# A gated cross-attention and mixture-of-experts block on one core: the values' eviction moves from VectorE to ScalarE, their biases go into the output's bias

## The chip, the cores and the metric

The kernel runs on one core of one Trainium2 chip. The metric is the device time of one execution in microseconds. The time before is the median of three runs.

## The reference

Sixteen sequences ("images" below) x of 512 x 256, each with a context of 1601 x 128, go through a gated attention block and a gated mixture of experts. Cut to what matters here, with 16 heads of 16 columns:

```python
h = layernorm(x)
q, k, v = heads(h @ Wq + bq), heads(h @ Wk + bk), heads(h @ Wv + bv)
y  = softmax(causal(q @ k.T / 4)) @ v
qc, kc, vc = heads(h @ Wcq + bcq), heads(ctx @ Wck + bck), heads(ctx @ Wcv + bcv)
y += softmax(qc @ kc.T / 4) @ vc
x = x + tanh(g_xattn) * (y @ Wp + bp)
x = x + tanh(g_ffn) * moe(layernorm(x))     # 32 experts, top 4, and one shared expert
```

Each row of a softmax sums to one. So a bias that is added to every row of v comes out of the attention unchanged, and (bv + bcv) @ Wp may be added to bp instead.

## The kernel before, in words

Attention is one program in five kinds of part: P, the first stage, which prepares the first image; F, M and L, the scores, exponentials and weighted sums of the images (F the first, M fourteen times, L the last); X, what is left of the last image. The experts follow, then a merge. Each engine runs its own program and waits on semaphores.

In F, M and L an image has 68 key tiles in two halves of the heads (ch 0 and 1), and each tile has two half steps. In a half step TensorE makes the scores of two heads (L594), then "items" that the tables at L165 to L191 deal to it, and once a tile the weighted sums of the tile before (L618, into the bank "outs"). ScalarE takes the exponentials of the scores (L809), then its share of the same items; VectorE does its share, that of some kinds a half step later (its function `second`). Items are: the splits of queries and keys into three bf16 pieces ("split": ScalarE L856, VectorE L1106 and L1109, GpSimd L1289), row maxima of the scores of a later group ("own" L696 to L701, "cross" L676, "rest" L685, reduced by VectorE at L1012), the values ("value"), the output projection, the router and so on.

Results of scores and items lie in a ring of seven PSUM banks, `pm`, which are claimed in the order of the program; a claim waits until the bank's last reader is done (`claim`, `take`).

A value item is one bank: four tiles of 128 context rows by 128 columns of v (L667), one tile of the last 65 rows, or the four tiles of the image's own rows (L658). There are five for each half of the heads: those of ch 0 for the next image stand late in an image's table, those of ch 1 early (`PLACED`, "value0" and "value1"). VectorE evicts a bank in `second` with one addition a tile (L1122): it adds the bias, which two loads spread over all partitions (bvb, bcvb, L1510 and L1511), and writes vt, whose heads lie 17 columns apart, with a column of ones that the start sets (L1180).

P is a list of items in the order of L196: transposes, the splits of ch 0, "stack" for groups 0 and 1, the values of ch 0, the maxima of group 0, their "whole" and "shift", the splits of ch 1. A "stack" loads pieces that the splits have stored; in P SP issues one half of its DMAs and ScalarE the other (`stack_loads`, L551), and after the last of them ScalarE issues sixteen DMAs that set rows of ones (`rows_of_ones`, L826 and L828). After P VectorE scales bp by the gate (L1188); TensorE, ScalarE and GpSimd wait for that (semaphore setup, 4) before F.

Of the kernel before, what the change touches and what calls it, by code (L numbers as in the profile page):

```python
# [11 lines left out]
ALU = mybir.AluOpType  # L12
# [79 lines left out]
T, C, TC, CC, H, D = 512, 256, 1601, 128, 16, 16  # L92
# [3 lines left out]
VE = D + 1  # L96
# [24 lines left out]
def max_items(g):  # L121

    out = [("own", g, pair, qt) for pair in range(2) for qt in range(NQ)]
    costs = [0.7 + 0.3 * qt for pair in range(2) for qt in range(NQ)]
    for pair in range(2):
        out += [("cross", g, pair, qt, part) for qt in range(NQ) for part in range(3)] + [("rest", g, pair)]
        costs += [1.2] * (3 * NQ) + [0.8]
    return out, costs
# [13 lines left out]
def split_items(ch):  # L142
    return [("split", ch, kind) for kind in KINDS]
# [49 lines left out]
def plan(kind):  # L193

    if kind == "P":
        return [[x] for x in [("trans", "ln1", kc) for kc in range(KC)] + split_items(0) + stack_items(0) + stack_items(1) + value_items(0)  # L196
                + max_items(0)[0] + [("whole", 0), ("shift", 0)] + split_items(1)]
    if kind == "X":
# [65 lines left out]
def sums_at(kind, n):  # L264
# [4 lines left out]
BANKS = {"trans": 1, "split": 1, "value": 1, "own": 2, "cross": 2, "rest": 2, "shift": 1, "outproj": 1, "router": 1,  # L269
         "hidden": 2, "shared": 1, "rank": 1, "spread": 2, "table": 1}  # L270

# [42 lines left out]
def build_attention(nc, B, x, ctx_t, w, scr, stacks, wall, table):  # L314
# [8 lines left out]
    with ExitStack() as ctx:  # L323
        def sb(name, shape, dt=F32):
            return ctx.enter_context(nc.sbuf_tensor(name, shape, dt))
# [12 lines left out]
        bcol = sb("bcol", [128, 4, 2])  # L338
        bvb = sb("bvb", [128, C])
        bcvb = sb("bcvb", [128, C])  # L340
        bpt = sb("bpt", [128, C])
# [105 lines left out]

        tagged = event("tagged", M=5, L=5, X=5)
        setup = event("setup", P=4)

# [113 lines left out]
        def pe_program(eng):  # L564
# [58 lines left out]
            def item(part, it):  # L623
# [121 lines left out]
                elif what == "spread":  # L745
                    for i in range(2):
                        dst = take(part, it, i)
                        pe.wait_ge(copied, part, 0)
                        eng.matmul(dst[64:128, :], sel[:, :], oc[:, i, :], start=True, stop=True).then_inc(ring.sem, 1)
                elif what == "table":  # L750
                    dst = take(part, it)
# [46 lines left out]
        def act_program(eng):  # L798
# [31 lines left out]
            def item(part, it):  # L830
# [15 lines left out]
                elif what == "split":  # L846
# [4 lines left out]
                    if part.fin:  # L851
                        full(act, part, ("shared", NQ - 1))
                        if ch == 1:
                            act.wait_ge(scattered, part, 16)
                        act.wait_ge(routed, part, 40 * ch)
                    eng.activation(split[piece % 2][:, at:at + n], pm[:, bank_of(part, it), 0:n], ACT.Identity,  # L856
                                     bias=bcol[:, i, ch:ch + 1]).then_inc(top.sem, 1)
                elif what == "shift":
                    g = it[1]
# [44 lines left out]
            act.wait_ge(loaded, start, LOADS)  # L904
            act.wait_ge(consts, start, CONSTS)
            run(start)
            act.wait_ge(late_in, start, LATE)
# [10 lines left out]
        def dve_program(eng):  # L918
# [72 lines left out]
            def item(part, it):  # L991
# [77 lines left out]
                elif what == "table":  # L1069
                    tables(part)  # L1070
                    full(dve, part, it)
                    eng.tensor_copy(tabt[0:2 * NC2, :], pm[0:2 * NC2, bank_of(part, it), 0:128]).then_inc(free_of(part, it), 1)
                elif what == "rank":
                    full(dve, part, it)
# [22 lines left out]
            def second(part, it):  # L1097
# [12 lines left out]
                elif what == "shift":  # L1110
                    dve.wait_ge(row0, part, shift_no(part, it[1]))
                    eng.scalar_tensor_tensor(out=mr[:, 1, :], in0=pm[0:32, bank_of(part, it), 0:128], scalar=-1.0, in1=mr[:, 0, :],
                                             op0=ALU.mult, op1=ALU.subtract).then_inc(free_of(part, it), 1)
                elif what == "value":
                    ch, k0, nk = it[1:]
                    full(dve, part, it)
                    dve.wait_ge(summed, part, 0 if ch else SLOTS // 2 if part.kind != "P" else 0)
                    cs = slice(128 * ch, 128 * ch + 128)
                    n = REST if k0 + nk == NCT and nk == 1 else 128
                    src = pm[0:n, bank_of(part, it), :]  # L1120
                    for i in range(nk):
                        op = eng.tensor_tensor(  # L1122
                            vt[ch][0:n, VW * (k0 + i):VW * (k0 + i + 1)].rearrange("p (h e) -> p h e", e=VE)[:, :, 0:D],
                            src[:, 128 * i:128 * i + 128].rearrange("p (h d) -> p h d", d=D),
                            (bvb if k0 >= NCT else bcvb)[0:n, cs].rearrange("p (h d) -> p h d", d=D), ALU.add)
                        if i == nk - 1:
                            op.then_inc(free_of(part, it), 1)
                elif what == "outproj":
# [56 lines left out]
            run(start)  # L1185
            dve.wait_ge(late_in, start, LATE)
            dve.wait_ge(gated, start, 1)
            eng.tensor_scalar(bpt[:, :], bpt[:, :], gates[:, 0:1], None, ALU.mult).then_inc(setup.sem, 1)  # L1188
            dve.wait_ge(setup, start, 4)
# [191 lines left out]
        def sp_program(eng):  # L1381
# [127 lines left out]
            eng.dma_start(wv[:, :, :], blocks("Wv")).then_inc(loaded.sem, 16)  # L1509
            eng.dma_start(bvb[:, :], w["bv"].partition_broadcast(128)).then_inc(loaded.sem, 16)  # L1510
            eng.dma_start(bcvb[:, :], w["bcv"].partition_broadcast(128)).then_inc(loaded.sem, 16)  # L1511
            for dst, n in ((ws1, "Ws1"), (ws3, "Ws3"), (ws2, "Ws2"), (wg, "Wg"), (wp, "Wp")):
# [390 lines left out]
```

## Time and profile before

| | us |
|---|---|
| median of three runs | 4459.09 (4450.23 to 4461.11) |
| the profiled execution, its own time | 4467.55 |
| its span, from the first instruction to the last | 4465.5 |
| first stage, until TensorE's first score | 105.1 |
| an image (F, M and L: 16 of them) | some 227 each |
| merge at the end | 4333 to 4465 |

Shares and durations below are of the profiled execution, whose own time is 8.5 us over the median. PE is TensorE's matmuls, PEld its weight loads, DVE VectorE, ACT ScalarE, POOL GpSimd; a q behind the name is the engine's sequencer, which issues DMAs. PEclk is the granted share of TensorE's clock, 1.00 for 2.4 GHz and 0.50 for 1.2. A row of the timeline gives start and duration in us, line, operation, tiles, how many instructions are merged, and in brackets the idle time before it and what ended it.

### The profile page before, as it was taken

Reading aid. Unit: us, or ns where it says so; the run is one execution under the profiler, and the core shown is the slowest. Engines: PE = TensorE matmul, PEld = TensorE weight load, DVE = VectorE, ACT = ScalarE, POOL = GpSimd, SP = SyncE. Lnnn points to the kernel's source line nnn. Section 1 sums busy time; section 2 is a strip of 40 time slices with the busy share of each in tenths; the row PEclk is TensorE's granted clock in tenths of the full one; section 3 lists DMA queues with packets and bytes.
Section 4 is the critical chain, followed back from the end, with each engine's and each line's share of the span. In section 5 each row is a group of like instructions: output and inputs, shape, how many; then the busy total and the mean of one; then the engine's idle time right before and its main releaser. Section 6 shows DMA issues by size and latency. Waiting matters only on the chain. (4 is left out here: it accounts for less than half of the span.)

```text
span 4465.5 us, 88822 instructions
## 1 busy us (share of the span) xinstructions
PE 4077.6 (91%) x30693; PEld 1723.0 (39%) x30693; DVE 3692.4 (83%) x8301; ACT 2662.2 (60%) x5523; POOL 1461.9 (33%) x2171
## 2 busy tenths in 40 slices
PE   5999999999999999999999999999999994999960
PEld 2333333333333333333333333333333322788850
DVE  6888889898989898989898989898989863677765
ACT  1666666665767666666666666666666662555530
POOL 1122323232323232323232323232323323566640
PEclk7999999999999999999999999999999997999985
DMA  5243434344444443434343434344444345555558
GB/s 135 80 100 98 125 96 124 93 123 99 118 105 118 105 118 91 120 93 125 96 116 100 122 100 122 99 121 100 119 104 115 103 119 172 168 168 171 170 179 376
DMA packets 347837, 558.88 MB, mean 125 GB/s; under 512 B 85396, under 2 KB 175108, under 8 KB 345408
## 3 DMA queue, kind: packets, MB, share of 16 engines
q1 hardware_dynamic: 283536, 400.18, 33.2%
q0 software_dynamic: 57008, 113.16, 9.0%
q10 hardware_dynamic: 6912, 40.56, 2.3%
q8 instruction: 226, 3.70, 0.4%
q14 instruction: 155, 1.27, 0.1%
HBM read 310.87 MB, written 223.63 MB: 120 GB/s over the span
## 5 line engine op out<-in xcount | busy, mean ns | idle before, releaser
L809 ACT ACTIVATE prob<-ring 128x512 f32<-128x512 f32 (+3 forms) x4352 | 2120.1, 564 | 979.0 <-PE ring L594 969.1
L1012 DVE TENSOR_REDUCE pmx<-ring 128x1 f32<-128x512 f32 (+1 forms) x3328 | 1983.5, 660 | 147.2 <-PE ring L676 133.6
L594 PE MATMUL ring<-stacks 64*128 64x512 bf16 (+1 forms) x8704 | 1250.0, 366 | 52.0 <-issue 32.3
L618 PE MATMUL outs<-prob,vt 128*32 128x512 f32 x8704 | 1089.5, 573 | 15.0 <-POOL prob L1219 14.2
L594 PEld LDWEIGHTS ring<-stacks 64*128 64x128 bf16 (+1 forms) x8704 | 323.2, 95 | 1113.1 <-issue 563.8
L676 PE MATMUL ring<-stacks 64*128 64x512 bf16 x3072 | 627.7, 387 | 17.8 <-DVE pmx L1012 8.8
L1289 POOL TENSOR_TENSOR split<-rest,split 128x512 bf16<-128x512 f32 (+1 forms) x224 | 218.7, 976 | 916.1 <-DVE split L1109 914.0
L1012 DVE TENSOR_REDUCE mc<-ring 128x1 f32<-128x128 f32 (+3 forms) x1024 | 428.8, 481 | 58.8 <-PE ring L701 58.3
L1762 POOL DMA_INDIRECT scratch_sums<-e_yo,e_tok x320 | 310.0, 969 | 214.3 <-DVE e_yo L1728 137.7
L676 PEld LDWEIGHTS ring<-stacks 64*128 64x128 bf16 x3072 | 189.0, 95 | 377.4 <-DVE pmx L1012 109.4
L1219 POOL TENSOR_SCALAR_AFFINE_SELECT prob<-prob 128x512 f32<-128x512 f32 x256 | 166.6, 651 | 485.8 <-ACT prob L809 484.1
L1619 PE MATMUL e_ph<-e_xt,e_we 128*128 128x256 f32 x1280 | 318.0, 391 | 4.7 <-ACT e_xt L1655 1.4
L618 PEld LDWEIGHTS outs<-prob,vt 128*32 128x32 f32 x8704 | 172.5, 109 | 375.2 <-issue 255.7
L1278 POOL DMA_INDIRECT scratch_slots<-split,rows x256 | 252.9, 988 | 93.4 <-issue 68.5
L856 ACT ACTIVATE split<-ring,bcol 128x512 bf16<-128x512 f32 (+1 forms) x224 | 142.4, 637 | 220.2 <-PE ring L645 155.2
L1619 PEld LDWEIGHTS e_ph<-e_xt,e_we 128*128 128x128 f32 x1280 | 231.1, 190 | 72.8 <-ACT e_xt L1655 42.4
L1106 DVE SCALAR_TENSOR_TENSOR rest<-ring,bcol,split 128x512 f32<-128x512 f32 (+1 forms) x224 | 152.2, 679 | 88.7 <-ACT split L856 88.7
L1664 ACT COPY e_we<-stacks 128x768 f32 x160 | 133.2, 832 | 126.0 <-issue 93.2
L696 PE MATMUL ring<-stacks 64*128 64x128 bf16 (+3 forms) x1024 | 155.3, 307 | 39.7 <-DMA stacks<-scratch_parts 13.1
L1628 PE MATMUL e_py<-e_we,e_act 128*128 128x256 f32 x640 | 164.7, 380 | 0.5 <-DVE e_act L1701 0.5
L1697 DVE SCALAR_TENSOR_TENSOR e_sl<-e_th,e_ph 128x256 f32<-128x256 f32 x160 | 67.4, 421 | 114.5 <-ACT e_th L1673 114.5
L1122 DVE TENSOR_TENSOR vt<-ring,bcvb 128x128 f32<-128x128 f32 (+1 forms) x416 | 92.8, 281 | 57.6 <-PE ring L667 57.3
(181 smaller groups left out, 3945.1 us busy)
## 6 DMA issues: line engine op xcount, KB each, us to landing
stacks<-scratch_parts SPq DMA_DIRECT2D x1512, 64.0 KB, 3.3
stacks<-scratch_parts SPq DMA_DIRECT2D x756, 68.1 KB, 2.8
scratch_parts<-split SPq DMA_DIRECT2D x64, 768.0 KB, 3.9
e_xin<-scratch_slots SPq DMA_DIRECT2D x160, 272.0 KB, 3.0
scratch_sums<-zero SPq DMA_DIRECT2D x64, 512.0 KB, 4.1
m_four<-scratch_sums ACTq DMA_DIRECT2D x16, 2048.0 KB, 37.3
scratch_parts<-split SPq DMA_DIRECT2D x32, 816.8 KB, 4.5
num<-oc POOLq DMA_DIRECT2D x256, 64.0 KB
```

What stands on the lines that cost most here:

```text
L594: mm = eng.matmul(dst[0:m, q0:T], kst[g][step][on, pair, k0:k0 + m], qst[g][step][on, pair, qc + q0:qc + T], start=step == 0, stop=step == 1)
L618: mm = eng.matmul(po[32 * j:32 * j + 32, q0:T], vt[ch][0:m, VW * vi + VE * hl:VW * vi + VE * hl + 32], prob[0:m, n % 2, j, q0:T], start=kt ...
L676: eng.matmul(dst, qst[g][0][on, pair, 128 * qt:128 * qt + 128], kst[g][0][on, pair, T + 512 * of:T + 512 * of + 512], start=True, stop=Tru ...
L696: eng.matmul(dsts[side][:, 0:n], qst[g][0][on, pair, T + 128 * qt:T + n], kst[g][0][on, pair, 0:n], start=True, stop=False)
L809: eng.activation(prob[0:m, n % 2, j, q0:T], pm[0:m, PLANS[part.kind].bank[i], q0:T], ACT.Exp, scale=SCALE).then_inc(exped.sem, 1)
L1012: eng.tensor_reduce(dst, src, AX.X, ALU.max).then_inc(free_of(part, it, side), 1)
L1219: eng.affine_select(out=prob[:, n % 2, :, q0:q0 + 128], in_=prob[:, n % 2, :, q0:q0 + 128], compare_op=ALU.is_ge, fill=0.0, base=0, patter ...
L1278: eng.indirect_dma_start(scr["slots"], bass.IndirectOffsetOnAxis(ap=rows[:, NQ * k + q:NQ * k + q + 1].bitcast(U32), axis=0), xs[:, ROW * ...
L1289: eng.tensor_tensor(last, rest[:, no % 2, 0:n], mid, ALU.subtract).then_inc(low.sem, 1)
L1619: op = eng.matmul(phd[i][:, m, :], we[g % UW][:, c0:c0 + H], xt[i][:, kc, :], start=kc == 0, stop=kc == KC - 1)
L1628: op = eng.matmul(py[i][:, q, :], act[i][:, 128 * q:128 * q + 128], we[g % UW][:, 2 * KC * H:], start=True, stop=True)
L1762: eng.indirect_dma_start(scr["sums"], bass.IndirectOffsetOnAxis(ap=tok[u][:, q:q + 1].bitcast(U32), axis=0), yo[g % UO][:, q, :], None).th ...
```

## The change

ScalarE evicts a bank of values with one copy (`eng.copy`, a branch "value" of its items, so in the half step itself and not in the one after); VectorE's branch goes. The two biases are loaded as columns (bvcol). At the end of P a new item "biases" adds them on VectorE, multiplies the sum, broadcast over 128 columns, with Wp on TensorE, and adds the product to bpt before bpt is scaled. ScalarE waits at its start until vt is set to ones.

```diff
-                + max_items(0)[0] + [("whole", 0), ("shift", 0)] + split_items(1)]
+                + max_items(0)[0] + [("whole", 0), ("shift", 0)] + split_items(1) + [("biases",)]]
...
+                elif what == "biases":
+                    dst = take(part, it)
+                    pe.wait_ge(late_in, part, LATE)
+                    pe.wait_ge(summed_bias, part, 1)
+                    for ch in range(2):
+                        mm = eng.matmul(dst[:, 0:C], bvs[:, ch:ch + 1].broadcast_to([128, 128]), wp[:, ch, :], start=ch == 0, stop=ch == 1)
+                        if ch == 1:
+                            mm.then_inc(ring.sem, 1)
...
+                elif what == "value":
+                    ch, k0, nk = it[1:]
+                    full(act, part, it)
+                    act.wait_ge(summed, part, 0 if ch or part.kind == "P" else SLOTS // 2)
+                    n = REST if k0 + nk == NCT and nk == 1 else 128
+                    eng.copy(vt[ch][0:n, VW * k0:VW * (k0 + nk)].rearrange("p (k h e) -> p k h e", h=8, e=VE)[:, :, :, 0:D],
+                             pm[0:n, bank_of(part, it), 0:128 * nk].rearrange("p (k h d) -> p k h d", h=8, d=D)
+                             ).then_inc(free_of(part, it), 1)
...
+            act.wait_ge(setup, start, 2)
             run(start)
...
+                elif what == "biases":
+                    dve.wait_ge(late_in, part, LATE)
+                    dve.wait_ge(gated, part, 1)
+                    eng.tensor_tensor(bvs[:, :], bvcol[:, 0, :], bvcol[:, 1, :], ALU.add).then_inc(summed_bias.sem, 1)
+                    full(dve, part, it)
+                    eng.tensor_tensor(bpt[:, :], bpt[:, :], pm[:, bank_of(part, it), 0:C], ALU.add).then_inc(free_of(part, it), 1)
+                    read(dve, part, it)
+                    eng.tensor_scalar(bpt[:, :], bpt[:, :], gates[:, 0:1], None, ALU.mult).then_inc(setup.sem, 1)
...
-                elif what == "value":
-                    ch, k0, nk = it[1:]
-                    full(dve, part, it)
-                    dve.wait_ge(summed, part, 0 if ch else SLOTS // 2 if part.kind != "P" else 0)
...
-                    for i in range(nk):
-                        op = eng.tensor_tensor(
-                            vt[ch][0:n, VW * (k0 + i):VW * (k0 + i + 1)].rearrange("p (h e) -> p h e", e=VE)[:, :, 0:D],
-                            src[:, 128 * i:128 * i + 128].rearrange("p (h d) -> p h d", d=D),
-                            (bvb if k0 >= NCT else bcvb)[0:n, cs].rearrange("p (h d) -> p h d", d=D), ALU.add)
...
-            dve.wait_ge(late_in, start, LATE)
-            dve.wait_ge(gated, start, 1)
-            eng.tensor_scalar(bpt[:, :], bpt[:, :], gates[:, 0:1], None, ALU.mult).then_inc(setup.sem, 1)
...
-            eng.dma_start(bvb[:, :], w["bv"].partition_broadcast(128)).then_inc(loaded.sem, 16)
-            eng.dma_start(bcvb[:, :], w["bcv"].partition_broadcast(128)).then_inc(loaded.sem, 16)
+            for i, n in enumerate(("bv", "bcv")):
+                eng.dma_start(bvcol[:, i, :], w[n].rearrange("(c p) -> p c", p=128), allow_slow_non_contiguous=True
+                              ).then_inc(loaded.sem, 16)
```

Two places show the order of the work. The first is ScalarE's queue in P of the kernel before, from the splits of ch 0 to the first shift; L551 and L826 with L828 are the stack loads and the rows of ones (the pair of ones comes eight times).

```order
L856 ACTIVATE split<-ring,bcol 128x65
L551 DMA stacks<-scratch_parts 16x2x1024 x12
L551 DMA stacks<-scratch_parts 16x2x1089 x6
...
L826 DMA stacks<-ones 2x33x128
L828 DMA stacks<-ones 2x4
L863 ACTIVATE mr<-ring 32x128
```

The same stretch of the changed kernel (its lines have other numbers):

```order
L865 ACTIVATE split<-ring,bcol 128x65
L552 DMA stacks<-scratch_parts 16x2x1024 x12
L552 DMA stacks<-scratch_parts 16x2x1089 x6
...
L835 DMA stacks<-ones 2x33x128
L837 DMA stacks<-ones 2x4
L872 COPY vt<-ring 128x32x16 x3
L872 COPY vt<-ring 65x8x16
L872 COPY vt<-ring 128x32x16
L880 ACTIVATE mr<-ring 32x128
```

The five copies of vt stand behind the stack loads and the rows of ones. The second place is VectorE's queue at the end of P of the changed kernel, between the last split and the first maxima of F:

```order
L1135 CAST split<-rest 128x65
L1094 TENSOR_TENSOR bvs<-bvcol 128x2
L1096 TENSOR_TENSOR bpt<-bpt,ring 128x256
L1098 TENSOR_SCALAR bpt<-bpt,gates 128x256
L1030 TENSOR_REDUCE mc<-ring 128x1 x16
```

Before, the cast was followed by the scaling of bpt alone; the two additions are new, with two matmuls of TensorE between them.

## Rows read from the trace of the kernel before

**Rows 1.** The page: busy us (share of the span) and instructions.
```profile
PE 4077.6 (91%) x30693; PEld 1723.0 (39%) x30693; DVE 3692.4 (83%) x8301; ACT 2662.2 (60%) x5523; POOL 1461.9 (33%) x2171
```
**Rows 2.** Windows start:end: us, busy PE, PEld, DVE, ACT, POOL, PEclk, DMA, GB/s.
```profile
0.00:105.00 105.00, 60.49 (x203) 23.58 (x203) 66.39 (x133) 11.39 (x20) 20.61 (x54) 0.73 0.50 130
50.00:86.00 36.00, 30.46 (x98) 6.73 (x92) 35.77 (x66) 0.00 (x0) 0.00 (x0) 0.50 0.43 81
103.00:109.00 6.00, 3.88 (x35) 2.55 (x36) 3.73 (x10) 2.17 (x4) 1.69 (x3) 0.50 0.51 168
...
1458.00:1685.00 227.00, 219.97 (x1758) 80.75 (x1758) 200.92 (x433) 147.88 (x305) 71.98 (x114) 0.98 0.42 109
```
**Rows 3.** Groups by line: out<-in, count, busy us, mean ns, idle before.
```profile
L1122 DVE TENSOR_TENSOR vt<-ring,bcvb 128x128 f32<-128x128 f32 (+1 forms) x416 | 92.8, 281 | 57.6 <-PE ring L667 57.3
...
L819 ACT COPY oc<-outs 128x512 f32<-128x512 f32 x128 | 77.0, 602 | 5.6 <-PE outs L618 5.0
...
L715 PE MATMUL ring<-wp,yg 128*128 128x256 f32 x256 | 65.5, 399 | 8.3 <-DVE yg L1068 8.2
...
L1122 DVE TENSOR_TENSOR vt<-ring,bvb 128x128 f32<-128x128 f32 x128 | 28.1, 282 | 5.8 <-PE ring L658 5.8
```
**Rows 4.** Timeline of the start: the second clear of vt, ScalarE's first copy.
```profile
16.16 2.00 DVE L1180 MEMSET vt<- 128x2328 f32 x1 [0.43 <-issue]
17.09 0.59 ACT L845 COPY xt<-ring 128x512 f32<-128x512 f32 x1 [9.76 <-PE ring L630]
```
**Rows 5.** Timeline of the first stage, from the stack loads to the first score.
```profile
33.66 19.62 ACTq L551 DMA_DIRECT2D stacks<-scratch_parts  x34
...
36.60 2.65 DVE L1122 TENSOR_TENSOR vt<-ring,bcvb 128x128 f32<-128x128 f32 x13
...
39.18 0.87 DVE L1122 TENSOR_TENSOR vt<-ring,bvb 128x128 f32<-128x128 f32 x4
...
49.03 0.40 PE L696 MATMUL ring<-stacks 64*128 64x256 bf16 x2
...
49.25 6.46 DVE L1012 TENSOR_REDUCE mc<-ring 128x1 f32<-128x128 f32 x16 [9.21 <-PE ring L701]
...
55.63 30.14 DVE L1012 TENSOR_REDUCE pmx<-ring 128x1 f32<-128x512 f32 x52
...
67.00 0.60 ACTq L828 DMA_DIRECT2D stacks<-ones  x1
...
104.69 0.34 DVE L1188 TENSOR_SCALAR bpt<-bpt,gates 128x256 f32<-128x256 f32 x1
...
105.12 1.04 PE L594 MATMUL ring<-stacks 64*128 64x512 bf16 x4 [7.64 <-issue]
```
**Rows 6.** Timeline of one image, after the last value bank of ch 1.
```profile
1482.49 0.87 DVE L1122 TENSOR_TENSOR vt<-ring,bvb 128x128 f32<-128x128 f32 x4
...
1483.28 3.67 DVE L1012 TENSOR_REDUCE pmx<-ring 128x1 f32<-128x512 f32 x6
...
1484.19 0.61 PE L594 MATMUL ring<-stacks 64*128 64x512 bf16 x4
...
1484.86 0.96 PE L594 MATMUL ring<-stacks 64*128 64x512 bf16 x4
1485.21 0.11 PEld L594 LDWEIGHTS ring<-stacks 64*128 64x128 bf16 x3 [0.47 <-DVE pmx L1012]
```
**Rows 7.** Timeline of the same image: a value item of ch 1, one of ch 0.
```profile
1467.68 3.28 ACT L809 ACTIVATE prob<-ring 128x512 f32<-128x512 f32 x6 [0.76 <-PE ring L594]
...
1618.52 3.15 ACT L809 ACTIVATE prob<-ring 65x512 f32<-65x512 f32 x6 [2.31 <-PE ring L594]
...
1620.05 0.88 DVE L1122 TENSOR_TENSOR vt<-ring,bcvb 128x128 f32<-128x128 f32 x4 [0.38 <-PE ring L667]
...
1621.61 0.59 ACT L819 COPY oc<-outs 128x512 f32<-128x512 f32 x1
...
1622.54 1.06 PE L618 MATMUL outs<-prob,vt 128*32 128x512 f32 x8
```

More of the change, by code:

```diff
@@ L269 @@
 BANKS = {"trans": 1, "split": 1, "value": 1, "own": 2, "cross": 2, "rest": 2, "shift": 1, "outproj": 1, "router": 1,
-         "hidden": 2, "shared": 1, "rank": 1, "spread": 2, "table": 1}
+         "hidden": 2, "shared": 1, "rank": 1, "spread": 2, "table": 1, "biases": 1}
 PLACES = (((0, 2), (11, 16)), ((2, 5), (16, 21)), ((5, 8), (21, 27)), ((8, 11), (27, 32)))
@@ L338, in build_attention @@
         bcol = sb("bcol", [128, 4, 2])
-        bvb = sb("bvb", [128, C])
-        bcvb = sb("bcvb", [128, C])
+        bvcol = sb("bvcol", [128, 2, 2])
+        bvs = sb("bvs", [128, 2])
         bpt = sb("bpt", [128, C])
@@ L448, in build_attention @@
         tagged = event("tagged", M=5, L=5, X=5)
+        summed_bias = event("summed_bias", P=1)
         setup = event("setup", P=4)
@@ L1113, in second @@
                                              op0=ALU.mult, op1=ALU.subtract).then_inc(free_of(part, it), 1)
-                elif what == "value":
-                    ch, k0, nk = it[1:]
-                    full(dve, part, it)
-                    dve.wait_ge(summed, part, 0 if ch else SLOTS // 2 if part.kind != "P" else 0)
-                    cs = slice(128 * ch, 128 * ch + 128)
-                    n = REST if k0 + nk == NCT and nk == 1 else 128
-                    src = pm[0:n, bank_of(part, it), :]
-                    for i in range(nk):
-                        op = eng.tensor_tensor(
-                            vt[ch][0:n, VW * (k0 + i):VW * (k0 + i + 1)].rearrange("p (h e) -> p h e", e=VE)[:, :, 0:D],
-                            src[:, 128 * i:128 * i + 128].rearrange("p (h d) -> p h d", d=D),
-                            (bvb if k0 >= NCT else bcvb)[0:n, cs].rearrange("p (h d) -> p h d", d=D), ALU.add)
-                        if i == nk - 1:
-                            op.then_inc(free_of(part, it), 1)
                 elif what == "outproj":
```

## The prediction

> **What bounds the kernel now.** I read the page first, then the windows, the groups by line, the waits, and last the timeline at three places. The page [rows 1] gives TensorE 91% of the span, VectorE 83%, ScalarE 60%. Such shares are means over unlike stretches, so the windows [rows 2] come next. In the stretch of one image (1458 to 1685 us) TensorE is busy 220 of 227 us at a granted clock of 0.98, VectorE 201, ScalarE 148. VectorE is close behind TensorE, but behind. In the first stage (0 to 105 us) TensorE is busy for 60 us only; from 50 to 86 us VectorE is busy 35.8 of 36.0 and ScalarE not at all. That stretch is one unbroken chain on VectorE, and nothing of the second stage runs before it ends. So there are two questions: what the moved work is worth in the stages of the images, and what it does to the first stage.
>
> The work that moves is small [rows 3]: 416 and 128 additions on VectorE, 92.8 + 28.1 = 120.9 us busy.
>
> **The change part by part, first stage.** The order of ScalarE's queue is the point. The copies stand behind the item "stack" of the first stage, that is behind 36 + 16 DMA issues.
>
> (a) *Start.* ScalarE now waits for both clears of vt ahead of its first copy. That copy began at 17.09 us; the second clear ends at 16.16 + 2.00 = 18.16 us [rows 4]. So the chain from ScalarE on (splits, their stores, the DMA issues) moves by 1.07 us. Bounds: 0, if a later load hides it, and 1.07. The two bias loads become small ones in the form of the four beside them; they come early in SP's queue and I cost them at nothing, since the clear of vt ends after the transposes could start anyway.
>
> (b) *Copies behind the DMA issues.* ScalarE issues its stack loads, the last 34 of them from 33.66 us for 19.62 us, and then the sixteen rows of ones; the last issue ends at 67.00 + 0.60 = 67.60 us [rows 5]. Before, VectorE evicted all five value banks from 36.60 us on, in the shadow of those DMAs. Now the first copy starts at 67.60 + 1.07 = 68.7 us. Who waits: the values hold five of the ring's seven banks. The first maximum ("own") finds the two others free, but the second, at 49.03 us before [rows 5], takes the banks of the first and second value items. Two copies of a whole bank at 0.602 us each (the nearest row: the copy of 128x512 out of PSUM at L819 [rows 3]) free them at 69.9 us. The second "own" starts there and not at 49.03: **+20.8 us**. Behind it VectorE's chain is the same as before, 6.46 us of short maxima and 30.14 us of long ones without a gap [rows 5], and the end of the stage hangs on it; nothing absorbs the delay. Bounds: 19.6 (no delay at the start, copies at no more than 0.54) to 21.2 (copies slower through the strided output).
>
> (c) *The biases.* The last row of VectorE's chain in the stage is the scaling of bpt at 104.69 us (0.34 us), and TensorE's first score starts right behind it at 105.12 [rows 5]. The change puts in front of it an addition of two columns, two matmuls of 128x256 and an addition of 128x256 out of PSUM. A matmul of that form takes 0.40 us at the full clock [rows 3]; from 103 to 109 us the granted clock is 0.50 [rows 2], so 0.80. Sum 2 x 0.80 + 2 x 0.34 = **+2.3 us** (the small addition at the price of the large one, which pays for the hand-overs). Bounds: 1.1 and 3.5.
>
> **The stages of the images.** Each image has ten value items, five for each half of the heads.
>
> (d) *VectorE.* It loses about 117 us of work here (120.9 less the 3.5 us of the first stage [rows 5]). What that is worth is decided where TensorE waits for VectorE just after an eviction. In one image I find one such place. At 1482.49 us VectorE evicts the last value bank (0.87 us) and goes straight on to six maxima; at 1485.21 us a score's load waits 0.47 us for one of these [rows 6]. TensorE's array stands still for about 0.35 us of it (its four matmuls take 0.96 us in place of 0.61). Without the eviction the maxima come early enough. Sixteen such halves give **-5.6 us**. At the other places VectorE waits for TensorE soon after the eviction, so that its early end is only a longer wait. Bounds: 0 and -117.
>
> (e) *ScalarE.* It gains ten copies an image of 0.6 us (two shorter). In most places they land in a pause: behind a value item TensorE goes on to the next scores, and ScalarE stands idle until these are there, 0.76 us up to 1467.68 for instance [rows 7]. A copy of 0.6 us fits there. One place has no pause: from 1618.52 us ScalarE works through six exponentials (3.15 us) and the copy of the outputs at 1621.61; the bank of values is full at 1620.05, where VectorE starts on it [rows 7]. The copy now falls between the exponentials, the outputs' copy ends at 1622.2 + 0.6 = 1622.8 plus the hand-over, and the weighted sums that wait for it start at about 1622.9 in place of 1622.54 [rows 7]: 0.35 us, in fifteen images **+5.3 us**. Bounds: 0, and 0.35 at each of the ten places, +55.
>
> **Sum.** 20.8 + 2.3 - 5.6 + 5.3 = +22.8 us. The profiled execution took 4467.55 us, so 4490 for such a one; it lies 8.5 us over the median of 4459.09, to which I add the same: **4482 us**.
>
> **A rule that speaks the other way.** VectorE is 83% busy and ScalarE 60% [rows 1]. The Trainium skill (Perfetto Trace Analysis, section "Optimizing Scalar/DVE Operations") says that when VectorE is saturated, handing some of its work to ScalarE may make sense. By that rule the images' stages would get shorter, which is the first rival; against it stands that TensorE is busier than VectorE [rows 2].
>
> **The rivals.**
> 1. *VectorE sets the pace* (faster). Place: the stretches in which it has no idle time in an image. If the 220 of 227 us of TensorE [rows 2] are largely waiting that counts as busy, 117 us of relief come back in part. It decides from 22.8 us on, a fifth of the 117; at a half, the time is 4482 - 58 = 4424 us. For it: VectorE is busy 201 of 227 us [rows 2]. Against it: even at the one place where TensorE waits for VectorE behind an eviction, 0.87 us of eviction cost it 0.35 [rows 6]. Chance 0.17.
> 2. *ScalarE delays more than one place an image.* If half of the ten places lose 0.35 us rather than one, that is 4 x 0.35 x 16 = 22 us more: 4504 us. For it: at two places exponentials run in rows of six. Against it: the pause of 0.76 us ahead of one of these rows [rows 7]. Chance 0.13.
> 3. *The first stage does not wait.* If a queue's compute instructions could overtake its DMA issues, or the second "own" found other banks, (b) would fall to nothing, and (a) and (c) leave +3: 4462 us. Against it: ScalarE's queue has its stores, issues and activations in the program's order. Chance 0.08.
>
> The forecast itself has 0.62.
>
> **How the numbers follow.** About 0.3%, 13 us, is what a measurement of this kernel can tell from no change: under 4445.7 is faster, over 4472.5 slower. Slower: the forecast, the second rival, little else, less a tenth of the forecast's own spread: 0.73. Same: the third rival and a first rival that only pays back the first stage: 0.15. Faster: the first rival from 2.3 us an image on: 0.12. For the range: the forecast's own bounds are 4475 to 4490; (d) at 2.6 us an image gives 4440 and (e) at twice the second rival's surplus, less the spread of (b), 4508. I take 4440 to 4508.
>
> **What would show it.** Right: in the profile after, the first copy of vt on ScalarE near 69 us, behind the last issue of the ones; TensorE's second "own" near 70 us; the long maxima ending near 106.5 us; the first score near 128 us; then an image every 224 to 229 us as before. Wrong: a first score near 108 us (third rival), or images shorter by over 1.5 us each (first rival), or exponentials that wait behind copies and images longer by over 1 us (second rival).

## The result, and the profile after

The changed kernel takes 4490.56 us (median of seven runs, 4478.48 to 4497.06) against 4459.09 for the kernel before (seven runs): ratio 1.0072, 95% interval 1.0055 to 1.009. It is slower, by some 32 us where 23 were forecast. Its profiled execution took 4497.06 us (span 4494.6), 29.5 over that of before.

The page of the changed kernel, busy time of each engine, and two windows, of the hole in the first stage and of one image (columns as in [rows 2]):

```profile
PE 4078.1 (91%) x30697; PEld 1726.6 (38%) x30697; DVE 3585.9 (80%) x7759; ACT 2731.0 (61%) x5683; POOL 1462.0 (33%) x2171
```

```profile
52.00:82.00 30.00, 5.68 (x48) 2.79 (x48) 6.11 (x16) 2.20 (x5) 0.00 (x0) 0.50 0.65 105
...
1494.00:1721.00 227.00, 219.83 (x1758) 80.79 (x1758) 194.51 (x400) 152.11 (x315) 72.01 (x114) 0.98 0.42 109
```

VectorE lost 106.5 us of work and ScalarE gained 68.8, as the change says (the additions' rows alone were 120.9 us and the copies' are 83.1; a row overlaps its neighbours on the engine). TensorE's part of an image did not move: 219.8 of 227 us after, 220.0 before [rows 2]. What moved is the first stage. Where VectorE was busy for 35.8 of 36 us before [rows 2], it now works 6.1 us out of 30 and waits.

The same timeline of the first stage after, from ScalarE's first copy to the first score (against [rows 4, 5]):

```profile
18.36 1.07 ACT L854 COPY xt<-ring 128x512 f32<-128x512 f32 x2 [11.14 <-DVE vt L1192]
...
34.91 19.34 ACTq L552 DMA_DIRECT2D stacks<-scratch_parts  x34
54.28 1.33 ACTq L835 DMA_DIRECT2D stacks<-ones  x1
...
57.02 1.88 ACTq L837 DMA_DIRECT2D stacks<-ones  x1
...
59.64 4.44 ACTq L837 DMA_DIRECT2D stacks<-ones  x1
64.11 0.82 ACTq L835 DMA_DIRECT2D stacks<-ones  x1
64.97 3.67 ACTq L837 DMA_DIRECT2D stacks<-ones  x1
...
73.75 0.59 ACTq L837 DMA_DIRECT2D stacks<-ones  x1
74.39 2.20 ACT L872 COPY vt<-ring 128x512 f32<-128x512 f32 x5 [39.68 <-issue]
```

```profile
75.61 0.40 PE L697 MATMUL ring<-stacks 64*128 64x256 bf16 x2 [23.85 <-ACT vt L872]
...
76.17 6.14 DVE L1030 TENSOR_REDUCE mc<-ring 128x1 f32<-128x256 f32 x14 [23.89 <-PE ring L702]
82.24 30.14 DVE L1030 TENSOR_REDUCE pmx<-ring 128x1 f32<-128x512 f32 x52
...
130.44 0.15 DVE L1094 TENSOR_TENSOR bvs<-bvcol 128x2 f32<-128x2 f32 x1
130.73 2.04 PE L756 MATMUL ring<-wp,bvs 128*128 128x256 f32 x4 [7.28 <-DVE bvs L1094]
132.81 0.42 DVE L1096 TENSOR_TENSOR bpt<-bpt,ring 128x256 f32<-128x256 f32 x1 [2.23 <-PE ring L756]
133.27 0.35 DVE L1098 TENSOR_SCALAR bpt<-bpt,gates 128x256 f32<-128x256 f32 x1
133.68 1.03 PE L595 MATMUL ring<-stacks 64*128 64x512 bf16 x4 [0.90 <-DVE bpt L1098]
```

Read from the bottom. The first score is at 133.68 in place of 105.12: **+28.56 us, nearly all of the profiled executions' difference of 29.5**. It waits for bpt, which the biases' chain delays. Ahead of that the long maxima (L1030, 52 in 30.14 us) begin at 82.24 in place of 55.63: +26.6. They follow the short ones, which waited 23.89 us for TensorE, which waited 23.85 us for ScalarE's copies of vt. These begin at 74.39, at once behind the last issue of the ones. Ahead of it all ScalarE's first copy waits for VectorE's clear of vt: 18.36 in place of 17.09.

In the images the two places that the prediction named are these. Behind the last value bank of ch 1:

```profile
1517.94 0.59 ACT L872 COPY vt<-ring 128x512 f32<-128x512 f32 x1 [1.91 <-PE ring L659]
...
1518.69 3.68 DVE L1030 TENSOR_REDUCE pmx<-ring 128x1 f32<-128x512 f32 x6 [0.51 <-PE ring L677]
...
1520.47 0.77 PE L595 MATMUL ring<-stacks 64*128 64x512 bf16 x4
1520.63 0.11 PEld L595 LDWEIGHTS ring<-stacks 64*128 64x128 bf16 x3 [0.28 <-DVE pmx L1030]
```

The maxima no longer have an eviction ahead of them, and yet TensorE's load still waits 0.28 us for one (0.47 before [rows 6]): VectorE now stands idle for 0.51 us until TensorE delivers. And at the first bank of ch 0:

```profile
1655.82 0.59 ACT L872 COPY vt<-ring 128x512 f32<-128x512 f32 x1
...
1656.29 1.11 ACT L818 ACTIVATE prob<-ring 128x512 f32<-128x512 f32 x2
...
1657.26 0.61 ACT L828 COPY oc<-outs 128x512 f32<-128x512 f32 x1
...
1657.47 0.64 POOL L1228 TENSOR_SCALAR_AFFINE_SELECT prob<-prob 128x512 f32<-128x512 f32 x1 [11.90 <-ACT prob L818]
...
1658.16 1.06 PE L619 MATMUL outs<-prob,vt 128*32 128x512 f32 x8 [0.17 <-POOL prob L1228]
```

The copy lies between the exponentials. The last of these end later, GpSimd's causal mask of them with them, and the weighted sums wait for the mask.

### The profile page after: what moved, and what is told of

Same layout as the page of the kernel before. It is cut to its first block and busy times, and to the rows that moved or that the text cites. A ratio compares the mean times of both kernels' runs of the same rounds, so it can differ in the third digit from the quotient of the medians.

```text
span 4494.6 us, 88434 instructions
## 1 busy us (share of the span) xinstructions
PE 4078.1 (91%) x30697; PEld 1726.6 (38%) x30697; DVE 3585.9 (80%) x7759; ACT 2731.0 (61%) x5683; POOL 1462.0 (33%) x2171
## 3 DMA queue, kind: packets, MB, share of 16 engines
q14 instruction: 152, 1.25, 0.1%
## 5 line engine op out<-in xcount | busy, mean ns | idle before, releaser
L1030 DVE TENSOR_REDUCE pmx<-ring 128x1 f32<-128x512 f32 (+1 forms) x3328 | 1983.7, 660 | 293.5 <-PE ring L677 273.6
L1030 DVE TENSOR_REDUCE mc<-ring 128x1 f32<-128x128 f32 (+3 forms) x1024 | 428.8, 481 | 106.6 <-PE ring L702 106.1
L872 ACT COPY vt<-ring 128x512 f32<-128x512 f32 (+1 forms) x160 | 83.1, 522 | 120.9 <-PE ring L659 46.5
```

The source lines that it names most:

```text
L1030: eng.tensor_reduce(dst, src, AX.X, ALU.max).then_inc(free_of(part, it, side), 1)
```

## The experiments

Times are ratios to the kernel before, run beside each; "first image" is by how much the scores of the first image, from its thirteenth tile on, come later than in the profile of before (a delay of the first stage shifts the whole image: +28.56 at the first score of the changed kernel and +28.57 at the later ones).

**The first stage: where the copies stand.** Two kernels move the five copies in ScalarE's queue. In the first the value items stand between the two groups of stack loads:

```diff
-[...] + stack_items(0) + stack_items(1) + value_items(0)
+[...] + stack_items(0) + value_items(0) + stack_items(1)
```

> The changed kernel with one list reordered: in the first stage the five value items stand between the two groups of stack loads, so ScalarE's copies stand behind 18 DMA issues and not behind 52. Theory (the copies wait in ScalarE's queue, and the second 'own' waits for their banks): copies near 45 us, the second 'own' back within 2 us of 50.4 us, the first score at 109 us in place of 133.7 (before: 105.1), the time 24 us under the changed kernel, some 4 us over the kernel before. Rival (the first stage is longer because its transfers are slower, whatever the order): copies early, but the second 'own' still past 65 us, the first score past 122 us, the time within 8 us of the changed kernel's. Rival (the images lose on ScalarE): the first score early, but the images longer than before, the time over 4480.

Measured: 1.0018 (1.0002 to 1.0034), 4464.87 us. The copies begin at 45.95 us, the short maxima stay one unbroken group, and the first score is at 110.00:

```profile
52.20 6.46 DVE L1030 TENSOR_REDUCE mc<-ring 128x1 f32<-128x128 f32 x16 [14.16 <-PE ring L702]
58.58 30.14 DVE L1030 TENSOR_REDUCE pmx<-ring 128x1 f32<-128x512 f32 x52
```

Moving the value items ahead of half of the loads gives back 24 of the 32 us. In the second kernel only the ones go behind the copies:

```diff
                     stack_loads(eng, act, part, it, (1,))
-                    if it == stack_items(1)[-1]:
-                        rows_of_ones()
...
+                    if part.kind == "P" and it == value_items(0)[-1]:
+                        rows_of_ones()
```

> The changed kernel with the sixteen DMAs that set the rows of ones issued behind the value copies and not ahead of them; the 36 stack loads stay ahead. It splits the delay. Theory: copies at 54.5 us (the end of the last stack load's issue), the second 'own' near 55.5 us in place of 75.7, the first score near 113.5 us, 20 us earlier than in the changed kernel, the time near 4470. Rival (the delay hangs on the stack loads, not on the ones): the first score past 125 us.

Measured, one execution: 4475.77 us. The copies begin at 54.36, the second group of short maxima at 56.15 (after 5.13 us of waiting), the first score is at 113.22. So each of the two rows of issues in front of the copies has its part: in these executions the ones some 20 us, the stack loads of group 1 some 3.

**What the term of 20.8 us missed.** In the changed kernel's profile the last issue ended at 74.34, not at 67.60 + 1.07. Three runs ask why. First the same kernel again:

> The changed kernel once more, for a second profile. If the length of the issues is the execution's own: the last issue of the ones ends anywhere between 67 and 76 us. If it belongs to the program: within 1 us of 74.3. In both cases the first value copy starts at once behind it, the second own 1.8 us after the first copy, and the first score 59.3 us after the first copy (133.68 - 74.39).

```profile
59.66 1.85 ACTq L837 DMA_DIRECT2D stacks<-ones  x1
...
66.91 0.59 ACTq L837 DMA_DIRECT2D stacks<-ones  x1
67.55 2.20 ACT L872 COPY vt<-ring 128x512 f32<-128x512 f32 x5 [33.16 <-issue]
```

Measured: last issue 67.50, first copy 67.55, second group of short maxima 69.33, first score 126.69, which is the 59.1 us behind the first copy. The 7 us between the two executions are the length of a few issues: the executions differ, not the program. (All the same this one took 4489.9 us.)

Then the store of zeros, which SyncE issues at 57.6 us, was moved to the end of the stage:

```diff
-                elif what == "whole":
+                elif what == "biases" or what == "whole" and part.kind != "P":
```

> The changed kernel, with SyncE's store of zeros in the first stage (512 KB, issued at 57.6 us, while ScalarE issues the rows of ones) issued at the end of the stage instead. Theory A (the long issues of the ones, 1.9 to 4.4 us against 0.6, come from this store's traffic): no issue over 1 us from the second on, the last ends near 65.6 us in place of 74.3, first copy of the values near 65.7, second own near 67.5, first score near 125, time about 4482, 8 us under the changed kernel. Theory B (they come from the stack loads ahead of them in the queues): long issues of 2 us and more stay, the last ends at 70 us or later, first score 129 to 134.

Measured: 1.0069 (1.0045 to 1.0093), 4487.45 us. Theory A falls: without that store one issue takes 5.42 us.

```profile
57.74 1.87 ACTq L837 DMA_DIRECT2D stacks<-ones  x1
...
60.35 5.42 ACTq L837 DMA_DIRECT2D stacks<-ones  x1
...
71.52 2.20 ACT L872 COPY vt<-ring 128x512 f32<-128x512 f32 x5 [38.24 <-issue]
```

Last, the ones were issued ahead of the stack loads:

```diff
+                    if it == stack_items(0)[0]:
+                        rows_of_ones()
                     stack_loads(eng, act, part, it, (1,))
-                    if it == stack_items(1)[-1]:
-                        rows_of_ones()
```

> The changed kernel with the sixteen rows of ones issued ahead of ScalarE's 36 stack loads in place of behind them. The store of zeros was ruled out as what lengthens some of these issues to between 1.9 and 5.4 us. Theory B (transfers of the stack loads ahead of them in the queue hold them up): all sixteen take 0.6 to 0.7 us apart from the first, and end 11 us after they begin, near 45.5; the 34 stack loads behind them then take 19.6 us as before or longer; the last issue ends near 65 us, the first copy right behind it, the first score near 125 (first copy + 59.3). Theory C (the small rows of ones themselves are slow to issue): issues of 2 us and more are among the sixteen here too, and the last issue ends at 70 us or later. In both cases the value copies still stand behind all 52 issues: a first score under 115 us would speak against the explanation of the first stage as a whole.

```profile
40.42 1.47 ACTq L837 DMA_DIRECT2D stacks<-ones  x1
...
45.97 17.43 ACTq L552 DMA_DIRECT2D stacks<-scratch_parts  x36
63.44 2.20 ACT L872 COPY vt<-ring 128x512 f32<-128x512 f32 x5 [29.04 <-issue]
```

Measured: 1.005 (1.0029 to 1.0071), 4477.67 us. The sixteen end at 45.93, none over 1.5 us; the loads behind them take 17.43 us, less than the 19.6 or more that were expected; the first copy is at 63.44 and the first score at 122.77, 59.3 behind it. Theory B's forecast came out, in one execution: ahead of the loads no issue of the ones is long, and behind them each of the twelve other profiles has one of 1.85 to 5.42 us. But the order is not all that changed, as windows of the changed kernel (its longest issue, then the time behind the last long one) and of the kernel with the ones first show:

```profile
59.64:64.08 4.44, 0.00 (x0) 0.00 (x0) 0.00 (x0) 0.00 (x0) 0.00 (x0) 0.50 1.09 159
69.00:74.00 5.00, 0.00 (x0) 0.00 (x0) 0.00 (x0) 0.00 (x0) 0.00 (x0) 0.50 0.15 36
```

```profile
39.00:42.00 3.00, 0.00 (x0) 0.00 (x0) 0.00 (x0) 0.00 (x0) 0.00 (x0) 0.50 0.89 304
42.00:46.00 4.00, 0.00 (x0) 0.00 (x0) 0.00 (x0) 0.00 (x0) 0.00 (x0) 0.50 0.48 114
```

In the changed kernel the long issues fall where the DMA engines are busy throughout (share 1.09), and issued early the ones meet a share of 0.89 and then 0.48. Busy DMA engines do not draw out every issue: at shares of 1.09 and 1.10 the loads of the kernel with the ones first took no more than 0.50 us each. Whether the place in the queue or the busy DMA engines draw an issue out is not separated here, nor what decides in which execution it is 0.6 and in which 4.4 us.

**The biases alone.** Their item moves from the end of the stage to a place ahead of the stack loads; the values stay late:

```diff
-[...] + split_items(0) + stack_items(0) [...] + split_items(1) + [("biases",)]
+[...] + split_items(0) + [("biases",)] + stack_items(0) [...] + split_items(1)
```

> The changed kernel with the biases' item alone moved, from the end of the first stage to a place ahead of the stack loads, so that its chain of 2.8 us and the scaling of bpt lie beside the DMAs; the values stay late. Isolates step (c). Theory: the long maxima end near 112.4 us as in the changed kernel, and the first score follows about 10.9 us behind them as in the version with all three moved: 123.3 in place of 133.7. If (c) is worth its 2.8 us at the end of the program, the first image gives back the rest, and the time is 3 to 4 us under the changed kernel's, about 4487; if the whole 10.4 us stay, 4480; if the first image gives all back, 4490.

Measured: 1.006 (1.0042 to 1.0079), 4481.01 us; first score 122.60, first image +22.4 where the changed kernel with its copies at the same time (74.39, here 74.23) has +28.6. So 6 us come off, more than the chain's 2.8: bpt's scaling at the stage's end goes with it, and about half of the 11 us at the first score is given back at the next, which waits for a split of VectorE.

**All three moved**, values between the stack groups, biases behind them, ScalarE's wait for vt at its first value copy:

```diff
-[...] + stack_items(0) + stack_items(1) + value_items(0) [...] + split_items(1) + [("biases",)]
+[...] + stack_items(0) + value_items(0) + [("biases",)] + stack_items(1) [...] + split_items(1)
...
+                    if part.kind == "P":
+                        act.wait_ge(setup, part, 2)
...
-            act.wait_ge(setup, start, 2)
```

> As the run with the values first, and the other two additions of the first stage are taken off its path too: the item of the biases stands right behind the value items, and ScalarE waits for the clear of vt at its first value copy and not at its start. Theory: the first score at 105 to 106 us as in the kernel before, the images 1 to 2 us shorter in all, the time 0 to 3 us under the kernel before: no change that can be measured, and 29 to 31 us under the changed kernel. Rival (relief of VectorE is worth more and the first stage hid it): over 13 us under the kernel before. Rival (the images lose): over 13 us above it.

Measured: 1.0008 (0.9993 to 1.0023), 4461.69 us; first score 96.74, first image -2.0. The first stage is repaired, even a little ahead of before, and the move to ScalarE still gains nothing.

**The images: VectorE's side.** In the kernel before, the evictions of the images shrink to one head of one tile a bank (most of the values are left out):

```diff
-                    for i in range(nk):
+                    few = 8 if part.kind == "P" else 1
+                    for i in range(nk if part.kind == "P" else 1):
```

> The kernel before, with the eviction of values in the images cut to one head of one tile a bank, on VectorE as before: it leaves out most of the values (the first stage evicts all). VectorE loses over 100 us of work in the images and ScalarE gains none, so this is the most that taking the eviction off VectorE can bring. Theory (TensorE sets the pace, one place an image gives 0.35 us): 4 to 10 us under the kernel before, images 0.2 to 0.6 us shorter. Rival (VectorE sets the pace): half or more of the 117 us, 58 us under the kernel before, images 3 us shorter or more.

Measured: 0.9983 (0.9967 to 0.9999), 4450.93 us. So 7.6 us by the ratio, 0.5 an image, and hardly over 15 us by the interval, is all that VectorE's relief is worth. The first rival's 58 us are out.

**The images: ScalarE's side.** All three moved, and each copy of the images made twice:

```diff
+                        copy().then_inc(copied_once.sem, 1)
+                        act.wait_ge(copied_once, part, value_items(ch).index(it) + (1 if ch else 6))
                     copy().then_inc(free_of(part, it), 1)
```

> The version with the value copies, biases and ScalarE's start all moved ahead, in which each of the ten value copies of an image is made twice on ScalarE, the second waiting for the first; the first stage is left as it was, and the result is the same. Doubles the suspected cost of step (e). 160 more copies of about 0.6 us on ScalarE, 96 us of work. Theory (ScalarE mostly has a pause there, one place an image has none): 0.35 to 2 us an image, so 5 to 35 us over the version without the doubling, which ran even with the kernel before: ratio 1.001 to 1.009. Rival 2 (ScalarE is on the path in half of the places or more): 50 to 96 us, ratio 1.011 to 1.022. If ScalarE never mattered: under 5 us, ratio at most 1.002.

Measured: 1.0072 (1.0054 to 1.009), 4486.55 us, 0.64% or 28 us over the kernel without doubling, for 155 more copies of 0.6 us. At the upper end of what the theory gave; not the second rival's 50. The trace says where. The time from a score's first matmul to the next one's (median of the fourteen M images, 136 such steps in each) grows by over 0.2 us at four steps only: 0.26, 0.38, 0.63 and 0.52 (the 3rd, 7th, 98th and 106th of the image); all steps together 1.74 us an image, 28 us in sixteen. The 3rd lies in a stretch whose length jumps (the first three steps together differ by 0.03); the other three are steady. The largest, the 98th, is the place of step (e).

**Folding without moving, and half of it.** Both have the biases early, and in neither does ScalarE wait for vt at its start. In the first ScalarE's branch is gone again, and VectorE evicts everything, one copy a bank without a bias; in the second VectorE copies the values of ch 0 and ScalarE those of ch 1:

```diff
-                elif what == "value":
...
+                elif what == "value":
+                    ch, k0, nk = it[1:]
+                    full(dve, part, it)
...
+                    eng.tensor_copy(vt[ch][0:n, VW * k0:VW * (k0 + nk)].rearrange("p (k h e) -> p k h e", h=8, e=VE)[:, :, :, 0:D],
```

```diff
-                elif what == "value":
+                elif what == "value" and it[1]:
...
+                elif what == "value" and not it[1]:
+                    ch, k0, nk = it[1:]
+                    full(dve, part, it)
```

> The biases folded early in the first stage, and all values still evicted by VectorE, in one copy a bank without a bias in place of four additions. Isolates the folding from the move to ScalarE. VectorE's work on a bank falls from 0.87 us to perhaps 0.6 (its copies of 128x512 in one piece, an estimate from the reduction of 128x512 at 0.62). Theory: the same 2 us from the first stage, and a third of the 5.6 us at place (d): ratio 0.999, not to be told from 1. The rival that VectorE sets the pace would give 0.27 x 160 = 43 us or a good part of it, ratio 0.990 to 0.997.

> A candidate: biases folded early in the first stage; the values of the first half of the heads (and with them all of the first stage's) are copied by VectorE, one copy a bank and without a bias, those of the second half by ScalarE. So place (d), behind the last value bank of the second half, is relieved, and place (e), the first bank of the first half, is left off ScalarE. First stage as before but for the scaling of bpt: first score near 96 us in place of 105, of which the version with all three moved kept 2 us after the third score. Theory (the steps (d) and (e) as in the prediction): -2 - 5.6 = -8 us, ratio 0.998. If the images are not moved by either engine's eviction: -2 us, ratio 0.9995. Over 1.000: the folding or ScalarE costs at other places than named.

Measured: folding alone 0.9983 (0.9972 to 0.9993), 4450.00 us, **the only version with the whole work that is faster than the kernel before**, by 7.6 us after the ratio (the medians, 4450.00 and 4453.88, lie 3.9 apart); half on ScalarE 0.9999 (0.9985 to 1.0012), 4458.5 us: its 8 us did not come. A bank's copy by VectorE and by ScalarE, groups by line of the folding kernel and of the one with all three moved:

```profile
L1136 DVE COPY vt<-ring 128x512 f32<-128x512 f32 x128 | 87.4, 683 | 62.3 <-PE ring L668 54.6 <-PE ring L659 7.0 <-issue 0.3
```

```profile
L874 ACT COPY vt<-ring 128x512 f32<-128x512 f32 x128 | 75.0, 588 | 92.2 <-PE ring L659 46.5 <-PE ring L668 34.6 <-issue 11.0
```

VectorE's four additions took 0.87 us a bank [rows 6], its one copy takes 0.68. The Trainium skill (Perfetto Trace Analysis, section "Optimizing Scalar/DVE Operations") says that performing larger operations can help a saturated engine. The time of a bank agrees, 0.87 to 0.68 us. How much of the gain comes from that and how much from the early biases (first image -1.4 us, below) is not separated; together they did more than the offloading, of which the same section speaks.

**All runs side by side.** For each kernel the time over the kernel before (its ratio less one, times the median of before beside it), what the profile's first image shows of it, and the rest, which belongs to the other stages:

| kernel | us over before | first image | rest |
|---|---|---|---|
| changed kernel (two profiles) | +32.1 | +28.6, +21.6 | +7 from their mean |
| store of zeros late | +30.7 | +25.7 | +5 |
| biases early | +26.7 | +22.4 | +4 |
| ones first | +22.3 | +17.7 | +5 |
| values first | +8.0 | +4.9 | +3 |
| all three moved | +3.6 | -2.0 | +6 |
| half on ScalarE | -0.4 | -2.7 | +2 |
| folding alone | -7.6 | -1.4 | -6 |
| little evicted | -7.6 | -0.9, from the 24th tile on +0.1 | -7 or -8 |

Each time has an interval of some 5 to 11 us to either side, so one row alone proves little; but the six kernels with all copies on ScalarE lie between +3 and +7, the one with half of them at +2, the two without any at -6 and -7. By differences of the medians the six lie between +4 and +9, the half at +7 and the last two at some -3: the order of the last two against the others stays, the sizes do not. Left out are the ones behind (one execution, +20.7 us, first image +9.3) and the doubled copies.

Where in the images the rest lies can be read from the single steps, on the mean of the M images. Two stretches jump in every kernel: the first three steps (5.0 to 8.1 us together) and the 90th to 95th. All the other steps without the 16th and the 98th take together 205.0 to 205.2 us in every kernel but the one with doubled copies. The 16th, place (d), is 0.19 us shorter in every kernel than in the one before, and the 98th, place (e), 0.24 us longer where ScalarE copies the values of ch 0; in F and L both are as before. So the steady effects are 14 x 0.19 = 2.7 us less and 14 x 0.24 = 3.4 us more. What the rows differ by beyond that lies in the stretches that jump (the last section shows the clock in them) or behind the images, and stays open.

## Why the prediction was right or wrong

The sign was as forecast, the place and the kind of wait in the first stage too, and the time lies in the range; in (b) and (c) a size was off, in (d) and (e) the reason. The time is 32 us over before, 9 more than forecast. On the mean of the two profiles the first image is 25.1 us late, 2 more than (b) and (c) said; the other 7 lie behind it, where (d) and (e) made -0.3, and with an interval of 8 us for the time they are hardly clear of noise.

- **(a) Start.** ScalarE's first copy moved by 1.27 us (17.09 to 18.36), its stack loads by 1.25. Forecast 1.07; the wait stands in the trace as an idle time ended by VectorE's vt.
- **(b) Copies behind the issues: the mis-sized term.** The chain was the one predicted: last issue, copies, second "own", maxima. But the sum took "the last issue ends at 67.60" from one execution as if it belonged to the program. In the changed kernel it was 74.34 and, in another execution, 67.50; with small edits elsewhere 71.47 and 74.18. The long maxima moved by 26.6 and by 19.8 us where 20.8 was said, within bounds of 19.6 to 21.2 that were far too narrow. [rows 5] held a warning: the sixteen issues took 14 us before as well, more than 16 x 0.60. The step from the first copy to the second "own" was as said, 1.22 us (74.39 to 75.61). Of the 26.6 us 0.9 are made up before the biases (130.44 less 104.69 is 25.75).
- **(c) The biases.** Forecast 2.3 us, measured 2.8 (130.44 to 133.27). The program's two matmuls are four in the trace, as the 256 at L715 [rows 3] are for 128 of the program: the sum took 0.40 us for a whole one, which is a half. At a granted clock of 0.50 the four took 2.04 us. That 1.6 came near was luck: four at 0.80 would be 3.2, but they overlap, each beginning some 0.43 to 0.56 us behind the one before. That an early place saves 6 us was not foreseen.
- **(d) VectorE's relief: near in what it is worth, wrong in why.** Forecast -5.6 us, at one place in sixteen images. The two kernels that only relieve VectorE show -6 and -7 (some -3 by the medians). But at the named place the step shrank by 0.19 us (2.12 to 1.92), not by 0.35: "Without the eviction the maxima come early enough" was wrong, since VectorE then waits 0.51 us for TensorE. And it shrank in the fourteen M images alone, 2.7 us in all. The others may be falls of the clock (below): with little evicted there were 2 at the ninety-third step, with folding alone 3, in the kernel before 7, and each costs 1.0 to 1.6 us there. With one profile of each that is argued, not shown.
- **(e) ScalarE's copies: the place was right, the wait another, and the sum stays open.** Forecast +5.3, 0.35 us in fifteen images. The named place does cost, 0.24 us (1.57 to 1.81) in fourteen images, but through GpSimd's mask of the exponentials, not through the copy of the outputs: [rows 7] showed six exponentials there, and in the trace of before the weight load of these sums already waits for the mask:

```profile
1622.54 0.16 PEld L618 LDWEIGHTS outs<-prob,vt 128*32 128x32 f32 x8 [0.32 <-POOL prob L1219]
```

  The kernels with and without the copies on ScalarE differ by 9 to 14 us (7 to 12 by the medians), of which the steady steps show 3.4. With single copies no other steady step grows; with doubled ones the 7th and the 106th do, so these two have little room left.
- **Rivals.** The first (VectorE sets the pace) is out: 7.6 us for nearly all of the relief. So is the third (the first stage does not wait). The second asked for 22 us more, from half of the ten places; one place grows, and some 6 us of the 22 are there, unexplained.

By the same section of the Trainium skill as in the prediction the images could have become shorter with some of VectorE's load on ScalarE, if VectorE counts as saturated at 83%. No run here shows that: with the first stage repaired the time is 1.0008 times that before, and with nothing moved 0.9983.

## What to carry to other kernels

Before compute goes to an engine that also issues DMAs, count the issues that stand ahead of it in that engine's queue, and take their length from several executions: a term that ends at a DMA issue needs bounds as wide as those vary. Idle time on the receiving engine is worth something only where the new work falls into it; a row of pauses (60% busy) did not take ten copies of 0.6 us an image for nothing. And of a change that does two things, each is worth trying alone: here the folding showed the gain, and with the move it was gone.

## What the runs showed of the hardware that was not expected

- The same form of DMA, 2 rows of 4 values, held ScalarE's queue for 0.59 us or for 4.44 us in one execution (5.42 in another kernel), and for no more than 1.47 us where the ones stand ahead of the stack loads. The Trainium skill (Perfetto Trace Analysis, section "What "DMA-bound" means") counts a sequencer that is solid with DMA slices as a bound of its own, and calls the window the making of descriptors and not the movement of data. The first part is what [rows 5] and the trace after show, 40 us of slices with the copies behind them; the second can't be all of it, with DMAs of the same size at 0.59 and 4.44 us.
- Four copies of 0.59 us and one of 0.28 from PSUM, one behind the other on ScalarE, end within 2.20 us, less than their sum of 2.66: neighbours overlap.
- The lengths of the M images jump between some 224 and 229 us in every kernel (226 and 230 with doubled copies). One stretch that does so is the ninety-third step of an image, with equal work. It and the step ahead of it in two images of the kernel before (windows):

```profile
706.68:709.19 2.51, 1.96 (x31) 0.91 (x27) 2.23 (x8) 1.27 (x3) 0.00 (x0) 1.00 0.20 67
709.19:711.18 1.99, 1.99 (x26) 0.77 (x25) 1.78 (x8) 1.35 (x3) 0.00 (x0) 1.00 0.04 10
...
932.00:934.80 2.80, 1.95 (x29) 0.91 (x25) 2.51 (x9) 1.27 (x3) 0.00 (x0) 1.00 0.17 55
934.80:938.03 3.23, 3.23 (x25) 1.01 (x24) 2.89 (x9) 1.34 (x3) 0.00 (x0) 0.58 0.04 8
```

  At a granted clock of 1.00 (2.4 GHz) it takes 1.99 us; in the other image the clock falls to 1.2 GHz for part of it (0.58 on the mean), and it takes 3.23. Ahead of that fall TensorE had waited longer: busy 1.95 of 2.80 us in place of 1.96 of 2.51, where it waits for VectorE's maxima. Over twelve profiles (168 such steps) 53 took 2.97 us or more, behind a step of 2.86 us on the mean and 2.65 at the least; the others stood behind 2.60 on the mean, but 25 of them behind 2.65 or more as well. So a wait of 0.3 us more for VectorE was followed by up to 1.6 us more in some images and by nothing in others.

  The first three steps of an image are the other such stretch. Two images of the kernel before (windows):

```profile
552.41:560.54 8.13, 7.94 (x40) 2.93 (x41) 2.99 (x8) 3.73 (x7) 2.71 (x5) 0.58 0.50 101
779.25:785.86 6.61, 6.43 (x42) 2.43 (x42) 2.95 (x8) 3.73 (x7) 2.66 (x5) 0.74 0.54 111
```

  At a mean granted clock of 0.58 they take 8.13 us, at 0.74 6.61; in one image of the folding kernel they took 5.04 at 1.00. These stretches make one profile's images uncertain by more than (d) and (e) together, which is why the two were judged by many runs.
